# The place of the second softmax reciprocal in VectorE's queue

**Trace summary.** How to read it: one execution, slowest core, us unless ns; L and a number is a source line. 1 busy time by engine, 2 the same in 40 slices (tenths; PEclk the granted TensorE clock), 3 DMA queues, 4 the chain that set the end, 5 groups by cost and what they waited for, 6 DMA issues and landing times.

```text
span 911.7 us, 14781 instructions
## 1 busy us (share of the span) xinstructions
PE 878.7 (96%) x4448; PEld 727.6 (80%) x4448; DVE 631.6 (69%) x1485; ACT 407.8 (45%) x1008; POOL 516.7 (57%) x520
## 2 busy tenths in 40 slices
PE   6999999999999999999999999999999999979987
PEld 6887888878787888788878888787878887868776
DVE  3566766777677767776767677776767677777786
ACT  2124445453535444545454444535354445544431
POOL 2245565566556565665665655656565655574563
PEclk9788999999999999999999999999999999988999
DMA  8416101010201010100100020101010101020001
GB/s 300 176 55 158 43 1 70 1 46 0 69 0 46 0 68 1 46 0 7 62 7 39 0 69 0 46 0 69 0 46 0 47 0 46 1 70 24 13 14 57
DMA packets 15351, 38.68 MB, mean 42 GB/s; under 512 B 2528, under 2 KB 3168, under 8 KB 13280
## 3 DMA queue, kind: packets, MB, share of 16 engines
q1 hardware_dynamic: 15328, 38.39, 12.6%
HBM read 36.29 MB, written 2.10 MB: 42 GB/s over the span
## 4 chain that ended last, share of the span: by engine, by line
PE 69%; DVE 11%; ACT 6%; issue 5%; POOL 4%; DMA 2%; SPq 1%; ACTq 0%; DVEq 0%; POOLq 0%
PE bank L364 20%; PE bank L366 19%; PE bank L365 19%; PE bank L409 7%; POOL ropeA L902 3%; ACT prob L702 2%; ACT pthi L708 2%; PE bank L469 1%; DMA acc<-in_bo 1%; DVE ropeB L1060 1%; DVE ropeB L1058 1%; DMA acc<-in_x 1%; POOL qklo L907 1%; DVE wolo L1255 1%; DVE ptlo L1085 1%
## 5 line engine op out<-in xcount | busy, mean ns | idle before, releaser
L914 POOL TENSOR_TENSOR prob<-prob,rinv 128x128 f32<-128x128 f32 (+3 forms) x256 | 188.7, 758 | 169.4 <-DVE rinv L1080 169.1
L364 PE MATMUL bank<-hThi,wqkvhi 128*128 128x512 f32 (+1 forms) x448 | 179.6, 401 | 1.4 <-DVE ropeB L1060 1.1
L702 ACT ACTIVATE prob<-bank,negmax 128x128 f32<-128x128 f32 (+3 forms) x256 | 134.5, 526 | 91.3 <-DVE negmax L1074 90.4
L365 PE MATMUL bank<-hTlo,wqkvhi 128*128 128x512 f32 (+1 forms) x448 | 175.2, 391 | 0.0
L366 PE MATMUL bank<-hThi,wqkvlo 128*128 128x512 f32 (+1 forms) x448 | 174.8, 390 | 0.0
L902 POOL TENSOR_TENSOR ropeA<-ropeA,ropeB 128x512 f32<-128x512 f32 x80 | 103.2, 1290 | 104.2 <-DVE ropeB L1060 103.6
L1085 DVE TENSOR_TENSOR ptlo<-bank,pthi 128x512 fp32r<-128x512 f32 x160 | 109.5, 685 | 65.5 <-ACT pthi L708 65.5
L688 ACT ACTIVATE qkhi<-ropeA 128x512 fp32r<-128x512 f32 x80 | 50.6, 632 | 229.7 <-POOL ropeA L902 229.7
L1074 DVE CUSTOM_DVE_ANT_0 bank<-bank,const 128x128 f32<-128x128 f32 (+3 forms) x256 | 125.2, 495 | 24.0 <-PE bank L366 21.9
L907 POOL TENSOR_TENSOR qklo<-ropeA,qkhi 128x512 fp32r<-128x512 f32 x80 | 103.3, 1291 | 60.2 <-ACT qkhi L688 60.2
L364 PE MATMUL bank<-wohi,ctxhi 128*128 128x512 f32 x256 | 107.0, 418 | 3.4 <-DVE ctxlo L1248 1.2
(11 more groups left out here) (150 smaller groups left out, 1492.0 us busy)
## 6 DMA issues: line engine op xcount, KB each, us to landing
rawq<-in_Wq SPq DMA_DIRECT2D x8, 1024.0 KB, 7.4
rawo<-in_Wo SPq DMA_DIRECT2D x8, 1024.0 KB, 4.8
rawo<-in_wmod SPq DMA_DIRECT2D x3, 1024.0 KB, 6.4
acc<-in_x SPq DMA_DIRECT2D x2, 1024.0 KB, 9.4
rawk<-in_Wk SPq DMA_DIRECT2D x8, 256.0 KB, 2.8
rawv<-in_Wv SPq DMA_DIRECT2D x8, 256.0 KB, 3.0
acc<-in_bo SPq DMA_DIRECT2D x8, 256.0 KB, 9.1
out<-acc SPq DMA_DIRECT2D x8, 256.0 KB, 2.0
```

The source lines that it names most:

```text
L364: nc.tensor.matmul(out, whi, xhi, start=start, stop=False)
L365: nc.tensor.matmul(out, whi, xlo, start=False, stop=False)
L702: nc.scalar.activation(prob[i % 2][:, h, 0:(i + 1) * P], s_bank[h][:, 0:(i + 1) * P], ACT.Exp, bias=negmax[:, i % 2, h:h + 1], scale=-1.0, ...
L914: nc.gpsimd.tensor_tensor(p, p, rinv[:, i % 2, h:h + 1].to_broadcast([P, (i + 1) * P]), ALU.mult).then_inc(s_prob, 1)
```

**Starting point.**

| | before |
|---|---|
| time of the runs, median | 913.9 us (913.84 to 915.04) |
| span of the profiled execution | 911.7 us |
| TensorE (PE) busy | 878.7 us, 96% |
| VectorE (DVE) busy | 631.6 us, 69% |
| GpSimd (POOL) busy | 516.7 us, 57% |
| ScalarE (ACT) busy | 407.8 us, 45% |
| granted TensorE clock, slices of the attention | 9 tenths |
| ScalarE's qkhi waited for GpSimd's rotation | 229.7 us, 77 times |
| GpSimd's normalisation waited for rinv | 169.1 us, 118 times |
| GpSimd's rotation waited for VectorE's rope | 103.6 us, 62 times |

**Reference program.**

```python
h = _layernorm(x) * (1 + ca) + sa
q, k, v = h @ Wq + bq, h @ Wk + bk, h @ Wv + bv        # 32, 8 and 8 heads of 128
q, k = _rope(q, pos), _rope(k, pos)
scores = jnp.einsum('bgrsd,bgtd->bgrst', qg, k) / jnp.sqrt(jnp.float32(D))
scores = jnp.where(causal, scores, jnp.finfo(scores.dtype).min)
probs = jax.nn.softmax(scores, axis=-1)
ctx = jnp.einsum('bgrst,bgtd->bgrsd', probs, v)
x = x + ga * (ctx @ Wo + bo)
...
x = x + gb * (_layernorm(x) * (1 + cb) + sb through the expert layer)
```

**Patch.** In VectorE's queue of a slot the second reciprocal leaves its place right behind the row maximum of head 3. It now stands behind the subtraction `pt_low(g, b, i, i)` of slots 2 and 3 and behind the first of two ropes. In the last slots of the last group the first rope would also move ahead of the row statistics, but there are no items there; the order of the other operations stays.

```diff
--- before.py
+++ after.py
@@ -1239,8 +1239,6 @@
                     def top(h):
                         if more:
                             maximum(*nxt, h)
-                            if h == 3:
-                                invert(*nxt, 1)
 
                     def ctx_low():
                         dve.wait_ge(s_ctxhi, slot(g, b, i) + 1)
@@ -1273,6 +1271,10 @@
                     top(3)
                     if i >= 2:
                         pt_low(g, b, i, i)
+                    if len(items) > 1:
+                        rope(*items[0])
+                    if more:
+                        invert(*nxt, 1)
                     if last and b == 1:
                         row_stats(i + 1)
                         if i == 1:
@@ -1280,8 +1282,6 @@
                             bias_row(1)
                         if i >= 1:
                             gate_product(i - 1)
-                    if len(items) > 1:
-                        rope(*items[0])
                     wo_low(2)
                     if last and (b, i) == (0, 3):
                         row_stats(0)
```

**After the run.** The edit cost 4.0% of the run time.

The change makes the kernel slower: 950.04 us, the median of 4 runs (947.85 to 952.45), against 913.87 us for the kernel before (4 runs, 912.61 to 915.04). The ratio is 1.0399, with a 95% interval of 1.0377 to 1.0422.

A forecast was written before the change was run, and what follows sets the result against it. The prediction took TensorE, busy 96% of the span, to bound this stretch. To 913.9 us it added 39 us, 25 us from slot 2 and 14 us from slot 3: 953 us, 8 times in 10 between 938 and 965 us.

The forecast's parts named there:

- The first step: Slot 2: rotations and qklo 2.2 us late, ptlo too; TensorE stands about 1.65 us in each of 15 slots, 25 us.
- a margin of 0.56 us: Slot 2's late ptlo: the transpose into its bank was said to have 0.56 us to spare against the 2.2 us delay.
- The second step: Slot 3: first rotation 2.2 us late with the weight split; TensorE loses 1.65 us in 7 slots, 0.35 us in 8, 14 us.
- The count of 8: Slot 3 without the weight split behind the normalisations: 8 such slots, each costing 0.35 us.
- The transposes of the normalised rows themselves: On TensorE: they come later than even the delayed normalisations end, so they add nothing.
- a lower clock after the stalls: Whole kernel: a possible miss in size, in which the clock drops after the stalls, giving 965 us.

**Why the prediction was right.**

**What happened.** The second reciprocal was put behind VectorE's first rope. The two normalisations on GpSimd that need it used to run in time in which GpSimd waited for that rope. Now they start when the rope ends, ahead of the rotations in GpSimd's queue. That pushes the second rotation back by 2.1 us in slot 2. ScalarE needs it first in the next slot, ahead of the exponential and of pthi, the transposed probabilities rounded. So what the rounding leaves (ptlo, by VectorE's subtraction) is late, and TensorE, which was busy 96% of the span, stands for it. This is the main cause of the loss: the time went from 913.87 to 950.04 us, and the slots behind the moved reciprocals account for 37 us.

**The mechanism.** The prediction had normalisations that run behind the rope push the second rotation back, and through ScalarE's qkhi also pthi, ptlo and TensorE's transpose. That holds. With the reciprocal moved behind the last ptlo but left ahead of the rope, the kernel took 915.5 us, the same as before within the uncertainty: the cost lies in standing behind the rope. With VectorE's queue left as before and GpSimd alone made to wait for the rope ahead of these normalisations, it took 948.7 us: nearly all of the loss with the inverses ready in time. With VectorE's queue as changed and GpSimd's first rotation put ahead of the late normalisations, it took 929.4 us, though they came later still: so it isn't their own lateness that costs. With ScalarE's qkhi put behind the first exponentials in slots 0 only, and the rest as changed, it took 939.6 us, and the slot that follows slot 3 of the first batch went from 10.40 to 8.52 us. In slot 3 itself the way through ScalarE's queue is read from the timeline and was not tried by a run.

The page Perfetto Trace Analysis of the Trainium skill, section "Tensor Engine Instruction (MATMUL, LD_WEIGHTS)", says that ScalarE, VectorE and GpSimd are strict FIFO. The trace agrees: in a slot 2 after the change the rotation's operand was ready at 416.42 us, and GpSimd took the rotation at 418.70 us, behind the normalisations.

**The first step, slot 2: 1.65 us in each of 15 slots, 25 us.** It was worked out as a delay of 2.2 us less a margin of 0.56 us that ptlo had ahead of the transpose. The slots 3 became longer by 1.69 us in the first batch and 1.72 us in the second. With the move in slot 2 alone the kernel took 939.4 us, 25 us more than the kernel before, run beside it (914.5 us). In a slot 2 of the first batch and the slot 3 behind it, counted from the addition into `acc` that ends slot 1, ptlo starts 2.1 us later than before (18.98 us against 16.92) and the transpose 1.6 us later (19.73 against 18.17), so a margin of 0.5 us was there. The delay was 0.1 us less than forecast, and the slot grew by 0.1 us more than its transpose. One thing was overlooked without harm: TensorE already stands in the scores ahead of that transpose, for 0.43 us, as the first item's qklo is late too. By the order of the queues this wait is not on top of the 1.7 us: ptlo doesn't depend on these scores, so without it TensorE would reach the transpose sooner and stand there longer.

**The second step, slot 3: 1.65 us in 7 slots with the weight split behind the normalisations, 0.35 us in 8 without it, 14 us.** The slots 0 that follow became longer by 1.54 us with the split and 0.34 us without it. The 0.55 us of idle time ahead of the second rotation, in which GpSimd waited for the second rope, absorbed that much of the delay. The count of 8 was one too high: slot 3 of the first batch in the last group has no ropes, so there are 7 such slots.

**Where the sum was 3 us too high.** The forecast was 953 us, and the four runs lie between 947.9 and 952.5 us. By slots, the moves in the loop's seven groups cost 7 x (1.69 + 1.72 + 1.54 + 0.34) = 37 us, as forecast for them. The forecast counted 2 us more in the last group, which runs outside the loop: 1.65 us for its slot 2, and 0.35 us for the slot 3 without ropes. The group loses nothing: its slot 3 of the first batch is 2.0 us longer, the next two slots are 1.8 and 2.0 us shorter, the one behind them is 0.8 us longer, and all eight together are 0.5 us shorter. There the delay meets other waits, of row statistics and the expert layer. Which of them takes it up wasn't tried.

**The transposes of the normalised rows themselves add nothing.** This held. After the change TensorE has no wait for these rows. With GpSimd's first rotation put ahead of them they come latest of all, and the transposes that read them still start without a wait, 0.5 us after they end.

**The clock.** The range left room for a lower clock after the stalls. It didn't come: the mean granted clock of the profiled execution was 0.979 of full speed before and 0.985 after. In a slot 3 of the first batch, before and then after, the granted clock is 1.00, the 2.4 GHz level, in both (columns: window, length, busy time and count of PE, PEld, DVE, ACT, POOL, then clock, DMA share and GB/s):

```profile
405.80:419.90 14.10, 14.10 (x78) 12.12 (x77) 9.86 (x23) 6.05 (x16) 7.94 (x10) 1.00 0.00 0
```

```profile
420.00:435.80 15.80, 14.64 (x78) 12.08 (x77) 9.80 (x23) 6.59 (x17) 7.80 (x9) 1.00 0.00 0
```

The same 78 matmuls take 1.7 us longer, and TensorE's busy time grows by only 0.54 us: the other 1.16 us is standing.

**What to carry to other kernels.**

An instruction of 0.16 us can cost 36 us when it moves, because of what its consumer has behind it in its own queue. Before such a move, ask when the consumer would run the work instead, what stands behind that work there, and follow the lateness until it meets idle time. Idle time absorbs a delay only where the engine waited for something that isn't late itself. The 0.55 us ahead of the second rotation of slot 3 was a wait for a rope, which was on time, and it absorbed 0.55 us. The 0.74 us ahead of qklo is a wait for qkhi, which comes from the late rotation. It absorbed nothing and stands unchanged in both kernels, before and then after:

```profile
404.43 1.30 POOL L907 TENSOR_TENSOR qklo<-ropeA,qkhi 128x512 fp32r<-128x512 f32 x1 [0.74 <-ACT qkhi L688]
```

```profile
420.74 1.27 POOL L907 TENSOR_TENSOR qklo<-ropeA,qkhi 128x512 fp32r<-128x512 f32 x1 [0.74 <-ACT qkhi L688]
```

GpSimd was busy 57% of the span and idle for 1.8 us right before the first rotation of slot 2. Work that still ends inside this idle time can be late for nothing: with the reciprocal behind the last ptlo but ahead of the rope, the normalisations came 1.1 us later, GpSimd's wait for the inverses grew from 169.1 to 202.0 us in total, its wait for the rope shrank from 103.6 to 72.7 us, and the time stayed the same (ratio 1.0013, 0.9991 to 1.0034). Behind the rope, the idle time was worth nothing to the same work.

The same page of the Trainium skill, Perfetto Trace Analysis, in the section "Optimization Strategy" under "Identifying Performance Opportunities", advises to look for the gaps on the engine that matters and for the semaphore that each waited on; here that gives ptlo, and the same question had to be asked again of pthi and qkhi on ScalarE and of the second rotation and the normalisations on GpSimd to reach the reciprocal.

**What the runs showed that was not expected.**

- Inverses that are ready early save little. With VectorE's queue as before and GpSimd alone waiting for the rope ahead of the second pair of normalisations, the kernel was to be about 5 us faster than the changed one, and took 948.7 us against 950.0. The slots 3 of the first batch kept their full length; the slots 3 of the second and both slots 0 were 0.11 to 0.12 us shorter.
- With qkhi behind the first exponentials in slots 0, slot 0 of the second batch took 8.52 us, less than the 8.86 us before the change. In slot 0 of the first batch the same edit saved nothing: the wait for ptlo went, and TensorE waited 0.41 us for ctxlo, the low part of the product with V, and 0.72 us for the low part of Wo instead. The code suggests why for Wo: GpSimd makes it behind a qklo that waits for the qkhi that was moved. No run tried this.
